# Scaling the second half of keys and queries one step later in the first four tiles, and squares ahead of a beta chain in the fifth

## The chip, the cores and the metric

The kernel runs on all 8 cores of one Trainium2 chip. Each core takes two of the sixteen sequences and runs the same program; the cores do not talk to each other. The metric is the time on the device in microseconds (us) of the slowest core.

## The reference, cut to what matters

```python
xn = layernorm(x)                                  # x: 16 x 2048 x 1024
q, k, v = xn @ Wq, xn @ Wk, xn @ Wv                # 16 heads of 64
beta = sigmoid(xn @ Wb + bb)                       # one per token and head
q, k = q / max(|q|, eps), k / max(|k|, eps)        # norm over each head's 64
scores = tril((q . k) * beta of the key)           # causal, no softmax
attn = (scores @ v) @ Wo
w = +1 where weights >= 0, else -1
ffn = clip((xn @ w.T) * scale + bias, -100, 100)
out = x + attn + ffn
```

## The kernel before, in words

A core works on 4096 tokens in 32 tiles of 128 (NTL). The attention is linear, so a tile needs scores only inside itself; all earlier tokens of its sequence are held in a 64 x 64 state per head, which lives in the PSUM bank pS. Every other result of TensorE (PE) goes to one of seven banks pB; a matmul group may claim a bank only when its earlier content has been read (claim waits on a count of the reader that bank_tables wrote down in advance).

The four first tiles (LEAD = 4) are worked on stage by stage, as the weights land: values of the four tiles (project "v"), the ffn product ("y"), the betas, then the keys of tiles 0 to 3, then the queries of tiles 0 to 3. From tile 4 on PE goes tile by tile. For tile 4 its order is beta logits, keys, queries, scores(0), values, context(0), ffn product, mix(0) (the product with Wo); for tile 5 it is beta logits, scores(1), keys and so on. Each key or query product of a tile has two halves of 512 columns (8 heads), each in a bank of its own.

The norm of a key half takes this path: ScalarE (ACT) squares the bank into the buffer sq (square, L528; two slots, so that square n waits until sum n-2 is done); VectorE (DVE) sums it by head (head_sums, L686); when both halves are summed DVE applies a lower bound (guard, L694); ACT computes ln and exp(-0.5 ln) (rk_of, L533 and L534); DVE multiplies that by beta (key_factor, L707); and DVE scales both halves out of their banks into kh (scaled, L699). Queries do the same with L539, L540 and no factor of beta. SyncE (SP) then transposes kh and qh to kT and qT by DMA, one transfer a tile. Only a scaled half gives its bank back.

Beta is computed from the logits that DVE copies to zb (logits, L681) and three steps of ACT (beta_of, L520 to L522).

Each engine follows its own order, written out by hand. DVE's after the scores of tile 0 are masked (L732) is: statistics of x tile 6 (stats, L649 to L652), shift(6) (L658), the eviction of tile 4's ffn product (ffn, L743), clip(4) (L747), mix(0) (L758), logits(5). The bank of ffn(4, 1) is claimed by the second half of scores(1), and the banks of mix(0) are claimed by the keys of tile 5. SP's queue in this stretch is: kT of tiles 0 to 3, qT(0), the transpose of xn tile 5, qT of tiles 1 to 3, the loads of x tiles 6 and 7, kT(4), qT(4). GpSimd (POOL) waits for qT(0) to land and then issues the eight loads of Wo (L908).

The order in DVE's first stages, for each key tile, is

```python
head_sums(ssk, t, n, 0)
head_sums(ssk, t, n + 1, 1)
n += 2
guard(ssk, t, n, guard_k)
key_factor(t)
keys(t)
```

Of the kernel before, what the change touches and what calls it, by code (L numbers as in the profile page):

```python
# [12 lines left out]
H = 16  # L13
# [8 lines left out]
LEAD = 4  # L22
# [3 lines left out]
KS = 5  # L26
QS = 4
# [108 lines left out]
def build_program(NB=2, L=2048):  # L136
# [33 lines left out]
    kh = nc.alloc_sbuf_tensor("kh", [128, KS * D], BF16)  # L170
    kT = nc.alloc_sbuf_tensor("kT", [128, KS * D], BF16)
    qh = nc.alloc_sbuf_tensor("qh", [128, QS * D], BF16)
# [19 lines left out]
    fk = nc.alloc_sbuf_tensor("fk", [128, 2 * H], F32)  # L192
    ssq = nc.alloc_sbuf_tensor("ssq", [128, 2 * H], F32)
    lnq = nc.alloc_sbuf_tensor("lnq", [128, 2 * H], F32)
    rq = nc.alloc_sbuf_tensor("rq", [128, 2 * H], F32)
# [54 lines left out]
    def slot(buf, t, n, c0=0, c1=D):  # L250
        return buf[:, (t % n) * D + c0:(t % n) * D + c1]

    def turns(t, n, first=0):

        return 16 * len(range(first + (t - first) % n, t + 1, n))

    def bank(key):
        return banks[bank_of[key]]

    def beta_count(t):  # L260
        return 1 if t < LEAD else t - LEAD + 2

    def last_in_batch(t):
        return t % CH == CH - 1
# [223 lines left out]
    def act_program(act):  # L488
        steps = [0]

        def settle(ins):

            steps[0] += 1
            ins.then_inc(act_step, 1)
            act.wait_ge(act_step, steps[0])
# [22 lines left out]
        def beta_of(t, c0, c1):  # L518
            act.wait_ge(frees["z_done"], beta_count(t))
            settle(act.activation(ez[:, c0:c1], zb[:, c0:c1], AF.Exp, scale=-1.0))  # L520
            settle(act.activation(lz[:, c0:c1], ez[:, c0:c1], AF.Ln, bias=1.0))
            act.activation(beta[:, c0:c1], lz[:, c0:c1], AF.Exp, scale=-1.0).then_inc(beta_done, 1)  # L522

        def square(key, n):
            act.wait_ge(bank_full, fill[key] + 1)
            if n >= 2:
                act.wait_ge(sum_done, n - 1)
            act.activation(sq[:, (n % 2) * 512:(n % 2 + 1) * 512], bank(key), AF.Square).then_inc(sq_done, 1)  # L528

        def rk_of(t):  # L530
            c = slice((t % 2) * H, (t % 2 + 1) * H)
            act.wait_ge(guard_k, t + 1)
            settle(act.activation(lnk[:, c], ssk[:, c], AF.Ln))  # L533
            act.activation(rk[:, c], lnk[:, c], AF.Exp, scale=-0.5).then_inc(rk_done, 1)  # L534
# [50 lines left out]
            n += 2  # L585
            rq_of(t)
        t = LEAD
        beta_of(t, (t % LEAD) * H, (t % LEAD + 1) * H)
        square(("k", t, 0), n)
        square(("k", t, 1), n + 1)  # L590
        rk_of(t)
        square(("q", t, 0), n + 2)
        square(("q", t, 1), n + 3)
# [49 lines left out]
    def dve_program(v):  # L643
# [39 lines left out]
        def head_sums(ss, t, n, j):  # L683
            c0 = (t % 2) * H + j * 8
            v.wait_ge(sq_done, n + 1)
            v.tensor_reduce(ss[:, c0:c0 + 8],  # L686
                            sq[:, (n % 2) * 512:(n % 2 + 1) * 512].rearrange("p (a c) -> p a c", c=DH),
                            AX.X, ALU.add).then_inc(sum_done, 1)

        def guard(ss, t, n, sem):  # L690

            c = slice((t % 2) * H, (t % 2 + 1) * H)
            v.wait_ge(sum_done, n)
            v.tensor_scalar(ss[:, c], ss[:, c], L2_EPS * L2_EPS, None, ALU.max).then_inc(sem, 1)  # L694

        def scaled(dst, key, by, name):
            c0 = (key[1] % 2) * H + key[2] * 8
            src = bank(key).rearrange("p (a c) -> p a c", c=DH)
            v.tensor_tensor(dst.rearrange("p (a c) -> p a c", c=DH), src,  # L699
                            by[:, c0:c0 + 8].unsqueeze(2).broadcast_to([128, 8, DH]),  # L700
                            ALU.mult).then_inc(frees[name], 1)

        def key_factor(t):
            c = slice((t % 2) * H, (t % 2 + 1) * H)
            v.wait_ge(rk_done, t + 1)
            v.wait_ge(beta_done, beta_count(t))
            v.tensor_tensor(fk[:, c], rk[:, c], beta[:, (t % LEAD) * H:(t % LEAD + 1) * H],  # L707
                            ALU.mult).then_inc(fk_done, 1)

        def keys(t):  # L710
            if t >= KS:
                v.wait_ge(kT_landed[t % KS], turns(t - KS, KS))
                v.wait_ge(state_full, t - KS - (t - KS) // CH + (0 if last_in_batch(t - KS) else 1))
            v.wait_ge(fk_done, t + 1)
            for j in range(2):
                scaled(slot(kh, t, KS, j * 512, j * 512 + 512), ("k", t, j), fk, "kh_done")

        def queries(t):
            v.wait_ge(rq_done, t + 1)
            if t >= QS:  # L720
                u = t - QS
                v.wait_ge(qT_landed[u % KS], turns(u, KS))
            for j in range(2):
                scaled(slot(qh, t, QS, j * 512, j * 512 + 512), ("q", t, j), rq, "qh_done")

        def mask_scores(t):
            for i in range(4):
# [73 lines left out]
        for t in range(LEAD):  # L801
            head_sums(ssk, t, n, 0)
            head_sums(ssk, t, n + 1, 1)
            n += 2
            guard(ssk, t, n, guard_k)
            key_factor(t)
            keys(t)
        for t in range(LEAD):
            head_sums(ssq, t, n, 0)
            head_sums(ssq, t, n + 1, 1)  # L810
            n += 2
            guard(ssq, t, n, guard_q)
            queries(t)
        t = LEAD
        logits(t)
        head_sums(ssk, t, n, 0)
# [3 lines left out]
        v.memset(pS[:, :], 0.0).then_inc(state_zero, 1)  # L820
        key_factor(t)
        keys(t)
        head_sums(ssq, t, n + 2, 0)
        head_sums(ssq, t, n + 3, 1)
        n += 4
        guard(ssq, t, n, guard_q)
        queries(t)
        mask_scores(0)
        stats(t + 2)
# [5 lines left out]
        for t in range(LEAD + 1, LEAD + 4):  # L835
            a, b = attended(t, NTL)
            logits(t)
            mask_scores(a)
            head_sums(ssk, t, n, 0)
            head_sums(ssk, t, n + 1, 1)  # L840
            guard(ssk, t, n + 2, guard_k)
            head_sums(ssq, t, n + 2, 0)
            key_factor(t)
            keys(t)
            head_sums(ssq, t, n + 3, 1)
            n += 4
            guard(ssq, t, n, guard_q)
            queries(t)
            mask_scores(b)
            stats(t + 2)  # L850
            shift(t + 2)
            mix(a)
            ffn(t, 0)
            ffn(t, 1)
            clip(t)
            mix(b)
# [124 lines left out]
    with nc.allow_low_precision(reason="bf16 matmul operand rounding"):  # L981
        with nc.Block() as block:
            block.tensor(pe_program)
            block.vector(dve_program)
            block.scalar(act_program)
            block.gpsimd(pool_program)
            block.sync(sp_program)
# [50 lines left out]
```

## Time and profile before

The median of three runs is 663.85 us (663.5 to 664.38). The profiled execution took 664.74 us; its slowest core, core 4, has a span of 663.1 us from the first to the last instruction, so 1.6 us lie around the span.

| | core 4 |
|---|---|
| PE busy | 632.3 us, 95% |
| DVE busy | 436.2 us, 66% |
| ACT busy | 255.8 us, 39% |
| POOL busy | 50.0 us, 8% |
| chain that ended last | PE 85%, DMA 5%, DVE 4%, issue 2%, ACT 1%, POOL 1% |
| spans of the 8 cores | 660.0 to 663.1 us |
| mean granted clock of TensorE | 0.987 to 0.992 of full speed |

How to read it: the busy share of an engine is an average over the whole span, while this change touches stages between 64 and 98 us. The chain that ended last tells which engine sets the time in each stretch. A time in a row is counted from the first instruction of its core. An instruction's duration includes its latency; two of the same kind in a row start closer together than that. In brackets stands the idle time of the engine ahead of the instruction and what ended it.

### The profile page before, as it was taken

The numbers are of one execution on the slowest core, as the hardware profiler recorded it, in microseconds if no ns is written. First come the engines' busy times: TensorE is split into PE (matmuls) and PEld (weight loads), VectorE is DVE, ScalarE is ACT, GpSimd is POOL, SyncE is SP. The second block draws the span as 40 slices with busy tenths as digits, with TensorE's granted clock in tenths as the row PEclk, the third lists the DMA queues.
The fourth block names the chain that finished last, engine by engine and source line by source line (L and its number), as shares of the span: only waits on it lengthen the run. The fifth ranks groups of instructions, "written<-read, shape, count | busy, mean of one in ns | idle before, by whom it ended". The sixth has DMA issues, their size and how long they took to land.

```text
span 663.1 us, 14385 instructions; the slowest of 8 cores (660.0 to 663.1 us)
## 1 busy us (share of the span) xinstructions
PE 632.3 (95%) x4832; PEld 306.4 (46%) x4832; DVE 436.2 (66%) x820; ACT 255.8 (39%) x599; POOL 50.0 (8%) x78
## 2 busy tenths in 40 slices
PE   2859979999999999999999999999999999999997
PEld 1314434444444444444444444444444444444443
DVE  4257777667666766666676667667666666766665
ACT  2303433433343344444344444433444443344331
POOL 5050020011010000000000000000000000000000
PEclk9879998999999999999999999999999999999999
DMA  8999898575576555656645565566556555544534
GB/s 186 211 265 174 119 136 202 110 178 118 121 176 111 118 110 125 142 128 128 112 116 112 131 138 128 128 112 123 105 126 134 136 128 111 122 103 96 109 83 112
DMA packets 117382, 88.26 MB, mean 133 GB/s; under 512 B 99648, under 2 KB 99648, under 8 KB 117312
## 3 DMA queue, kind: packets, MB, share of 16 engines
q1 hardware_dynamic: 106800, 58.22, 37.4%
q0 software_dynamic: 10512, 29.14, 25.9%
q8 instruction: 41, 0.67, 0.4%
q14 instruction: 29, 0.24, 0.1%
HBM read 55.12 MB, written 16.78 MB: 108 GB/s over the span
## 4 chain that ended last, share of the span: by engine, by line
PE 85%; DMA 5%; DVE 4%; issue 2%; ACT 1%; POOL 1%; DVEq 0%; ACTq 0%; POOLq 0%
PE pB L340 58%; PE pB L354 17%; DMA outt<-wfT 5%; PE pB L402 3%; PE pB L369 3%; PE pB L391 2%; PE pB L299 1%; PE pS L411 1%; DVE ssq L686 1%; DVE ssk L686 1%; PE pB L332 1%; DVE qh L699 1%; POOL Wv L895 1%; DVE sT L732 1%; ACT sq L528 1%
## 5 line engine op out<-in xcount | busy, mean ns | idle before, releaser
L354 PE MATMUL pB<-Wo,ctxT 128*128 128x512 bf16 x512 | 115.7, 379 | 0.7 <-ACT ctxT L550 0.5
L340 PE MATMUL pB<-Wq,xnT 128*128 128x512 bf16 x488 | 114.8, 380 | 0.0
L340 PE MATMUL pB<-Wk,xnT 128*128 128x512 bf16 x488 | 110.3, 380 | 0.0
L340 PE MATMUL pB<-Wv,xnT 128*128 128x512 bf16 x472 | 108.3, 383 | 0.2 <-DVE kh L699 0.2
L340 PE MATMUL pB<-Wf,xnT 128*128 128x512 bf16 x472 | 106.8, 379 | 0.0
L528 ACT ACTIVATE sq<-pB 128x512 f32<-128x512 f32 x126 | 74.6, 597 | 70.8 <-PE pB L340 66.5
L732 DVE TENSOR_TENSOR sT<-pB,mask 128x512 bf16<-128x512 f32 x128 | 79.2, 681 | 0.5 <-issue 0.2
L354 PEld LDWEIGHTS pB<-Wo,ctxT 128*128 128x128 bf16 x512 | 49.9, 98 | 60.7 <-issue 1.3
L340 PEld LDWEIGHTS pB<-Wv,xnT 128*128 128x128 bf16 x472 | 46.5, 99 | 57.1 <-issue 2.6
L686 DVE TENSOR_REDUCE ssq<-sq 128x8 f32<-128x512 f32 x64 | 43.4, 684 | 43.3 <-ACT sq L528 43.0
L340 PEld LDWEIGHTS pB<-Wf,xnT 128*128 128x128 bf16 x472 | 45.8, 98 | 54.5
L340 PEld LDWEIGHTS pB<-Wk,xnT 128*128 128x128 bf16 x488 | 45.4, 98 | 53.8
L340 PEld LDWEIGHTS pB<-Wq,xnT 128*128 128x128 bf16 x488 | 45.6, 98 | 52.3
L758 DVE TENSOR_TENSOR outt<-outt,pB 128x512 f32<-128x512 f32 x64 | 43.7, 687 | 35.5 <-PE pB L354 35.5
L911 POOL DMA_DIRECT2D outt<-x x31 | 26.7, 861 | 534.0 <-DVE outt L758 534.0
L686 DVE TENSOR_REDUCE ssk<-sq 128x8 f32<-128x512 f32 x64 | 43.4, 684 | 34.7 <-ACT sq L528 34.4
L699 DVE TENSOR_TENSOR qh<-pB,rq 128x512 bf16<-128x512 f32 x63 | 40.6, 686 | 25.0 <-ACT rq L540 25.0
L743 DVE TENSOR_TENSOR outt<-pB,bias_all 128x512 f32<-128x512 f32 x63 | 41.0, 686 | 8.6 <-PE pB L340 8.3
L520 ACT ACTIVATE ez<-zb 128x16 f32<-128x16 f32 (+1 forms) x29 | 6.3, 217 | 102.3 <-DVE zb L681 101.0
L545 ACT CAST vt<-pB 128x512 bf16<-128x512 f32 x63 | 36.1, 579 | 23.2 <-PE pB L340 21.6
L699 DVE TENSOR_TENSOR kh<-pB,fk 128x512 bf16<-128x512 f32 x63 | 40.6, 687 | 3.3
L511 ACT ACTIVATE xn<-xf,nmr,rstd 128x1024 bf16<-128x1024 f32 x28 | 34.7, 1240 | 15.4 <-DVE nmr L658 15.4
(83 smaller groups left out, 451.0 us busy)
## 6 DMA issues: line engine op xcount, KB each, us to landing
xf<-x SPq DMA_DIRECT2D x32, 512.0 KB, 4.8
outt<-x POOLq DMA_DIRECT2D x31, 512.0 KB, 6.4
out<-outt SPq DMA_DIRECT2D x31, 512.0 KB, 2.7
outt<-wfT POOLq DMA_DIRECT2D x8, 512.0 KB, 26.2
Wv<-wv POOLq DMA_DIRECT2D x8, 256.0 KB, 17.1
Wk<-wk POOLq DMA_DIRECT2D x8, 256.0 KB, 19.6
Wq<-wq POOLq DMA_DIRECT2D x8, 256.0 KB, 28.6
Wo<-wo POOLq DMA_DIRECT2D x8, 256.0 KB, 10.6
```

The lines of the kernel that those rows point to most:

```text
L340: ins = pe.matmul(b, slot(xnT, t, XTS, di * 128, di * 128 + 128), W[:, di * D + j * 512:di * D + j * 512 + 512], start=(di == 0), stop=(di ...
L354: ins = pe.matmul(b, slot(ctxT, t, CS, c * 128, c * 128 + 128), Wo[:, p * D + j * 512:p * D + j * 512 + 512], start=(c == 0), stop=(c == P ...
L369: ins = pe.matmul(into[h01][:, i * 128:(i + 1) * 128], kT[rows, c0:c0 + 128], qT[rows, c0:c0 + 128], start=True, stop=True)
L511: act.activation(slot(xn, t, XNS), slot(xf, t, XS), AF.Identity, bias=nmr[:, c:c + 1], scale=rstd[:, c:c + 1]).then_inc(affine, 1)
L528: act.activation(sq[:, (n % 2) * 512:(n % 2 + 1) * 512], bank(key), AF.Square).then_inc(sq_done, 1)
L545: act.copy(slot(vt, t, KS, j * 512, j * 512 + 512), bank(key)).then_inc(frees["v_ev"], 1)
L686: v.tensor_reduce(ss[:, c0:c0 + 8], sq[:, (n % 2) * 512:(n % 2 + 1) * 512].rearrange("p (a c) -> p a c", c=DH), AX.X, ALU.add).then_inc(su ...
L699: v.tensor_tensor(dst.rearrange("p (a c) -> p a c", c=DH), src, by[:, c0:c0 + 8].unsqueeze(2).broadcast_to([128, 8, DH]), ALU.mult).then_i ...
L732: v.tensor_tensor(sT[:, i * 512:(i + 1) * 512].rearrange("p (a c) -> p a c", c=TL), bank(key).rearrange("p (a c) -> p a c", c=TL), mask[:, ...
L743: v.tensor_tensor(o, bank(key), bias[:, j * 512:j * 512 + 512], ALU.add).then_inc(frees["y_ev"], 1)
L758: v.tensor_tensor(o, o, bank(key), ALU.add).then_inc(frees["w_add"], 1)
L911: pool.dma_start(slot(outt, t, OS), x_hbm[t * TL:(t + 1) * TL, :], accum_op=ALU.add).then_inc(x_added[t % OS], 16)
```

## The change

In DVE's order for the first four tiles, the second half of a tile's keys is no longer scaled right after the first. It is scaled in the next tile's turn, between that tile's guard and its factor; the last one goes behind the guard of the first query tile. For queries it is the same, and the last half stands ahead of logits(4). In ACT's order for tile 4 the two squares of the keys now stand ahead of the three steps of beta. keys and queries of all later tiles issue the same instructions as before, with the waits of the second half written out once more.

```diff
@@ act_program
         t = LEAD
-        beta_of(t, (t % LEAD) * H, (t % LEAD + 1) * H)
         square(("k", t, 0), n)
         square(("k", t, 1), n + 1)
+        beta_of(t, (t % LEAD) * H, (t % LEAD + 1) * H)
         rk_of(t)
@@ dve_program
-        def keys(t):
+        def keys_half(t, j):
             if t >= KS:
                 v.wait_ge(kT_landed[t % KS], turns(t - KS, KS))
                 v.wait_ge(state_full, t - KS - (t - KS) // CH + (0 if last_in_batch(t - KS) else 1))
             v.wait_ge(fk_done, t + 1)
-            for j in range(2):
-                scaled(slot(kh, t, KS, j * 512, j * 512 + 512), ("k", t, j), fk, "kh_done")
+            scaled(slot(kh, t, KS, j * 512, j * 512 + 512), ("k", t, j), fk, "kh_done")
...
+        def queries_half(t, j):
...
+        def keys(t):
+            keys_half(t, 0)
+            keys_half(t, 1)
+
+        def queries(t):
+            queries_half(t, 0)
+            queries_half(t, 1)
@@ the four key tiles, then the four query tiles
             guard(ssk, t, n, guard_k)
+            if t > 0:
+                keys_half(t - 1, 1)
             key_factor(t)
-            keys(t)
+            keys_half(t, 0)
         for t in range(LEAD):
             head_sums(ssq, t, n, 0)
             head_sums(ssq, t, n + 1, 1)
             n += 2
             guard(ssq, t, n, guard_q)
-            queries(t)
+            if t == 0:
+                keys_half(LEAD - 1, 1)
+            else:
+                queries_half(t - 1, 1)
+            queries_half(t, 0)
+        queries_half(LEAD - 1, 1)
         t = LEAD
         logits(t)
```

## Rows read from the trace of the kernel before

**Rows 1.** The spans of the cores, with the mean granted clock.
```profile
core 0: 662.7 us, clock 0.989
...
core 4: 663.1 us, clock 0.987
```

**Rows 2.** Timeline of PE, core 4: start, us, line, tiles, count, idle before.
```profile
88.11 3.61 PE L340 MATMUL pB<-Wk,xnT 128*128 128x512 bf16 x16
91.56 3.62 PE L340 MATMUL pB<-Wq,xnT 128*128 128x512 bf16 x16
...
98.86 0.40 PE L369 MATMUL pB<-qT,kT 64*128 64x128 bf16 x8 [3.35 <-DVE kh L699]
99.45 5.30 PE L340 MATMUL pB<-Wv,xnT 128*128 128x512 bf16 x16 [0.20 <-DVE kh L699]
...
105.38 0.57 PE L402 MATMUL pB<-sT,vt 128*64 128x128 bf16 x12 [0.40 <-DVE sT L732]
...
113.33 0.62 PE L369 MATMUL pB<-qT,kT 64*128 64x128 bf16 x16
113.89 3.63 PE L340 MATMUL pB<-Wk,xnT 128*128 128x512 bf16 x16
```

**Rows 3.** Timeline of DVE, core 4, in the key stage and the query stage.
```profile
69.68 0.18 DVE L694 TENSOR_SCALAR ssk<-ssk 128x16 f32<-128x16 f32 x1
70.65 0.17 DVE L707 TENSOR_TENSOR fk<-rk,beta 128x16 f32<-128x16 f32 x1 [0.79 <-ACT rk L534]
70.93 1.29 DVE L699 TENSOR_TENSOR kh<-pB,fk 128x512 bf16<-128x512 f32 x2
72.13 1.27 DVE L686 TENSOR_REDUCE ssk<-sq 128x8 f32<-128x512 f32 x2
...
81.15 0.17 DVE L694 TENSOR_SCALAR ssq<-ssq 128x16 f32<-128x16 f32 x1
82.05 1.29 DVE L699 TENSOR_TENSOR qh<-pB,rq 128x512 bf16<-128x512 f32 x2 [0.72 <-ACT rq L540]
```

**Rows 4.** Timeline of ACT, core 4, the second square of key tile 1.
```profile
67.50 0.60 ACT L528 ACTIVATE sq<-pB 128x512 f32<-128x512 f32 x1 [0.33 <-PE pB L340]
```

**Rows 5.** Timeline of DVE, core 4, from tile 4's logits to the masked scores of tile 0.
```profile
93.68 0.17 DVE L681 TENSOR_TENSOR zb<-pB,bb_all 128x16 f32<-128x16 f32 x1
...
96.78 0.18 DVE L694 TENSOR_SCALAR ssk<-ssk 128x16 f32<-128x16 f32 x1
...
98.02 1.29 DVE L699 TENSOR_TENSOR kh<-pB,fk 128x512 bf16<-128x512 f32 x2
...
102.77 2.47 DVE L732 TENSOR_TENSOR sT<-pB,mask 128x512 bf16<-128x512 f32 x4
```

**Rows 6.** Timeline of DVE, core 4, from the statistics of x tile 6 to mix(0).
```profile
107.61 0.69 DVE L649 BATCH_NORM_STATS2 bn<-xf 128x6 f32<-128x512 f32 x1 [2.37 <-DMA xf<-x]
...
110.48 1.28 DVE L743 TENSOR_TENSOR outt<-pB,bias_all 128x512 f32<-128x512 f32 x2
...
112.47 0.68 DVE L758 TENSOR_TENSOR outt<-outt,pB 128x512 f32<-128x512 f32 x1
```

**Rows 7.** Timeline of PE, core 0: the first keys of tile 5.
```profile
113.80 2.54 PE L340 MATMUL pB<-Wk,xnT 128*128 128x512 bf16 x11 [1.06 <-DVE outt L758]
```

**Rows 8.** Timeline of PE, core 6: the same matmuls.
```profile
112.17 3.40 PE L340 MATMUL pB<-Wk,xnT 128*128 128x512 bf16 x15 [0.59 <-DVE outt L758]
```

**Rows 9.** Timeline of POOL, core 4, the loads of Wo.
```profile
87.17 4.23 POOL L908 DMA_DIRECT2D Wo<-wo  x8 [43.80 <-DMA qT<-qh]
```

**Rows 10.** Timeline of SP's queue, core 4, the issue of qT(3).
```profile
93.83 7.79 SPq L940 DMA_TRANSPOSE qT<-qh  x1
```

**Rows 11.** DMA queues of core 4 from 96 to 98 us: packets, MB, share.
```profile
q0 software_dynamic: 201, 0.36, 95.1%
q1 hardware_dynamic: 201, 0.05, 18.4%
```

**Rows 12.** Core 4, 101 to 102 us: busy times, then granted clock, DMA, GB/s.
```profile
101.00:102.00 1.00, 1.00 (x3) 0.30 (x2) 0.44 (x1) 0.30 (x2) 0.00 (x0) 0.50 1.11 195
```

More of the change, by code:

```diff
@@ L714, in keys @@
             v.wait_ge(fk_done, t + 1)
-            for j in range(2):
-                scaled(slot(kh, t, KS, j * 512, j * 512 + 512), ("k", t, j), fk, "kh_done")
-        def queries(t):
+            scaled(slot(kh, t, KS, j * 512, j * 512 + 512), ("k", t, j), fk, "kh_done")
+        def queries_half(t, j):
             v.wait_ge(rq_done, t + 1)
@@ L722, in queries @@
                 v.wait_ge(qT_landed[u % KS], turns(u, KS))
-            for j in range(2):
-                scaled(slot(qh, t, QS, j * 512, j * 512 + 512), ("q", t, j), rq, "qh_done")
+            scaled(slot(qh, t, QS, j * 512, j * 512 + 512), ("q", t, j), rq, "qh_done")
+        def keys(t):
[4 more added lines that the diff above has]
+            queries_half(t, 1)
         def mask_scores(t):
```

## The prediction

> **What bounds the kernel now.** I read the spans of the cores first: core 4 is the slowest with 663.1 us, core 0 has 662.7 [rows 1], so two cores set the metric almost alike. The chain that ended last, in the page's part 4, is 85% PE, so the change can only win where PE waits. From 64 to 98 us that chain leaves PE and runs through DVE and ACT, though PE itself is full there: DVE has fallen behind, and PE pays at the end, in one place. At tile 4 the second half of scores(0) waits 3.35 us for the scaled keys of tile 4, and the values wait 0.20 us more [rows 2]. These 3.55 us are the whole prize.
>
> In the timeline of DVE the lag is seen to grow. One key tile takes 3.82 us: guard at 69.68, 0.79 us idle until ACT has the root, factor at 70.65, two scalings from 70.93, next sums at 72.13, 2.45 us after the guard; the two sums and the way to the next guard take the other 1.37 [rows 3]. PE delivers a tile's 16 matmuls in 91.56 - 88.11 = 3.45 us [rows 2]. For queries the idle time is 0.72 us and the period some 3.47 us, guard 81.15 to scaling 82.05 being 0.90 [rows 3]. So DVE loses on the keys and never catches up on the queries.
>
> Behind the stall I read on to the next place where PE depends on something that this chain does not move. That is x tile 6: DVE stands 2.37 us idle before its statistics at 107.61, for a DMA; the ffn eviction follows at 110.48 and mix(0) at 112.47, in DVE's fixed order [rows 6]. PE starts the keys of tile 5 at 113.89 on core 4 without a wait [rows 2], but on core 0 it has already waited 1.06 us for that same mix(0) [rows 7] and on core 6 0.59 us [rows 8]; cores 1 and 3 lie between these two.
>
> **The change, part by part.**
>
> *Scaling in the gap.* No instruction is added: the same halves are scaled, each some 0.60 us of DVE's time (two show as 1.29, and the next sum starts 1.20 after the first [rows 3]). The half now starts some 0.10 us behind the guard and is through at 0.70, while the factor can't start before 0.97 [rows 3]: it is wholly hidden by ACT's two steps, and ACT isn't delayed. For queries it is through at 0.70 against 0.90. So each tile would be 0.60 us shorter: keys 3.22, queries 2.87 us. Both are now under PE's 3.45, so PE becomes the supply. That limit is near already: the second square of key tile 1 waited 0.33 us for PE [rows 4]. Stepping through, with a sum 0.70 us behind its square and the guard 0.77 behind the second sum: the second square of a tile can start 0.31 us after PE leaves that tile, that is for the last query tile at 88.2; sums to 89.7 (guard); q(2,1) hidden; q(3,0) at 90.6, q(3,1) at 91.2, logits of tile 4 at 91.8 instead of 93.68 [rows 5]: 1.9 us earlier.
>
> *Squares ahead of beta.* PE leaves the keys of tile 4 at 91.56 [rows 2], so the second square can run at 91.87, second sum at 92.57, guard at 93.34 instead of 96.78 [rows 5]: 3.44 us earlier, of which 1.9 came from the first part and 1.5 from not waiting for the logits. The beta steps then run at 92.4 to 93.2 in ACT's idle time while DVE sums; the root is only due at 93.6 to 94.0, so their move costs nothing. Were the sums absent they would cost about 0.8 us. Keys of tile 4 are scaled at 98.02 - 3.43 = 94.6.
>
> *What was moved past what.* Each second half comes later by the next tile's sums: k(0,1) by 1.5 us, k(3,1) by 0.6, q(0,1) by 0.2 by the same stepping. kT transposes wait in SP's queue for it, but none is used before 95. The bank of k(3,1) is wanted by PE at 86, and it is scaled at 79.8. qT(0) comes 0.2 us later, and POOL's loads of Wo stand behind its landing at 87.17 [rows 9]; bounds 0 and 0.6. Thus nothing in the DMA stretch starts earlier for the change, save qT(3), by 1.9 us.
>
> *Where the stall goes.* Scores(0) would start its second half at 94.6 + 0.84 = 95.4, with no wait to speak of. Values: 96.0; their second half needs the bank of q(4,0), 1.2 us wait; masked scores come 3.43 us earlier than 102.77 [rows 5], so context(0) goes on at 101.95 instead of 105.38 [rows 2], and PE arrives at scores(1) at 109.9 instead of 113.33. There its second half claims the bank of ffn(4,1). DVE evicts that one behind the statistics of x tile 6. If x lands when it did, the second eviction starts at 110.48 + 0.60, and its bank is free at 111.9; the first half of mix(0) at 112.47 frees the next one at 113.3. The keys of tile 5 start at 113.3 to 113.5 instead of 113.89 on core 4, and at 113.6 to 113.8 on core 0, where they waited for just this. Of 3.4 us some 0.5 and 0.1 are left.
>
> *Does x come earlier?* Its load stands in SP's queue behind qT(3), whose issue took from 93.83 to 101.62 [rows 10]: it is held up by the queue, not by its start, so 1.9 us of earlier start are swallowed there. In the stretch in which Wo is loaded both queues moved 201 packets in 2 us [rows 11], so x gets through when Wo is done. I take a shift of 0 us; the bounds are +0.6 (the later qT(0)) and -1.9 (all of qT(3)'s lead comes through). The Trainium skill, page DMA: Bandwidth & Descriptors, section Queues, rings and completion order, says that an engine takes turns between the queues for which it has work; the equal counts agree. By it alone a transfer queued earlier could use turns earlier, which would give the -1.9.
>
> *The clock.* The values of tile 4, right behind the old stall, took 5.30 us for 16 matmuls [rows 2], and the granted clock was 0.50 from 101 to 102 us [rows 12], the lower level, 1.2 GHz. Full-speed work of the kind takes 3.45. That loss of 1.85 us cost nothing, since the masked scores came later still. In the changed kernel PE would wait at the end of scores(1): from 110.2 to 111.9 and, after 0.4 us of work, from 112.3 to 113.4 on core 4; on core 0, whose work before it is 1.2 us earlier, 109.0 to 112.2 and 112.5 to 113.6. That is as much idle time as before, at a place where nothing hides what follows: the keys and queries of tile 5 are PE-bound. I take 1.85 us; bounds 0 (the clock stays) and 3.7 (twice as long low). The Trainium skill, page TensorE: Matmul & The Clock Gate, section Why this matters for your kernels, warns of idle gaps of TensorE between bursts for this reason. It speaks against any change that moves a wait to a place where TensorE is the bound.
>
> **The sum.** From the keys of tile 5 on PE runs as before: 663.1 - 113.89 = 549.2 us. Core 4: 663.1 - 0.5 + 1.85 = 664.5. Core 0: 662.7 - 0.1 + 1.85 = 664.5. The slowest of them and of the cores behind them by about 1 us gets a little more by the scatter of the clock's loss: 664.6, so +1.5 us on the span of 663.1. The profiled run, 664.74, would be 666.2; it lies 0.9 above the median of 663.85, so the median becomes 665.3 us.
>
> **The rivals.** A measurement of this kernel can tell about 0.2%, 1.33 us.
>
> (a) The wait moves to x tile 6 and the clock's loss comes to lie on the path: 665.3 us, own range 664.5 to 666.7. For it: two shown cores that already wait there, and the 5.30 us. Chance 0.52.
>
> (b) The wait moves, but the clock stays up in tile 5, because the remaining waits are broken up by bits of work, or the earlier gap at the values takes the drop and shortens the later one. Then -0.1 to -0.5: 663.5 us, range 662.9 to 664.2. Chance 0.27.
>
> (c) Faster: x tile 6 lands earlier, since qT(3) is out of the way sooner. With all 1.9 us through, core 4's keys of tile 5 start 2.4 us earlier and core 0's 2.0; the leftover wait is under 2 us and the clock likely stays: 661.8 us. If x never mattered the full 3.43 come through: 660.4. It decides from 1.3 us of earlier landing. Against it: the 7.79 us of issue. Chance 0.17.
>
> (d) The gap isn't filled: the half scaled ahead of the factor delays it, because ACT's answer is quicker than the half. The rows give 0.70 against 0.97; were it 0.3 us late each tile, DVE would still be ahead of now, and the result is as in (b) or no change. Chance 0.04.
>
> **How the numbers follow.** Slower by over 0.2% (above 665.2) is some 0.8 of (a), with a little of a late x tile: 0.44. Within 0.2% is the rest of (a), (b) and (d): 0.39. Faster by over 0.2% is (c): 0.17. The range reaches from the upper part of (c) to (a) with a longer low clock on the slowest core: 662.3 to 666.9.
>
> **What would show it.** DVE's key tiles at PE's pace of 3.45 us, logits(4) near 91.8, keys of tile 4 scaled near 94.6, and no 3.35 us ahead of scores(0). Then in the PE waits: scores(1) and the keys of tile 5 waiting for outt (L743, L758), 3 to 4 us together; statistics of x tile 6 at the old time with 5 to 6 us idle of DVE before them; low granted clock from some 112 us on. The prediction is wrong if x tile 6's statistics start before 106.3 on core 4, or if the granted clock stays at 1.00 behind the new wait.

## The result and the profile after

The changed kernel takes 667.35 us, the median of 10 runs, against 664.06 us for the kernel before. The ratio is 1.0049 with a 95% interval of 1.0039 to 1.0059, so it is slower by some 3.3 us. (Executions in which a die ran disturbed are left out of every ratio and mean here; without them the median of the changed kernel is 666.94.) The direction and the place were forecast. The size was not: 665.3 us was predicted, and the range ended at 666.9.

The profiled execution took 665.47 us, less than any of the timed ones, so its rows show the mechanism better than the full size. The spans, the slowest two of them:

```profile
core 0: 663.9 us, clock 0.987
...
core 6: 663.9 us, clock 0.990
```

DVE on core 0, first in the key and query stages, then from the logits of tile 4 on:

```profile
69.01 0.17 DVE L694 TENSOR_SCALAR ssk<-ssk 128x16 f32<-128x16 f32 x1
69.12 0.69 DVE L699 TENSOR_TENSOR kh<-pB,fk 128x512 bf16<-128x512 f32 x1
69.97 0.17 DVE L707 TENSOR_TENSOR fk<-rk,beta 128x16 f32<-128x16 f32 x1 [0.16 <-ACT rk L534]
70.25 0.69 DVE L699 TENSOR_TENSOR kh<-pB,fk 128x512 bf16<-128x512 f32 x1
...
88.38 0.17 DVE L681 TENSOR_TENSOR zb<-pB,bb_all 128x16 f32<-128x16 f32 x1
...
91.18 1.29 DVE L699 TENSOR_TENSOR kh<-pB,fk 128x512 bf16<-128x512 f32 x2
...
107.34 0.69 DVE L649 BATCH_NORM_STATS2 bn<-xf 128x6 f32<-128x512 f32 x1 [8.94 <-DMA xf<-x]
```

The half that was moved fits between guard and factor, as computed: the factor's wait falls from 0.79 us [rows 3] to 0.16. The next lines of the story are on PE, core 0:

```profile
84.47 0.35 PE L332 MATMUL pB<-Wb,xnT 128*128 128x16 bf16 x8
84.68 3.61 PE L340 MATMUL pB<-Wk,xnT 128*128 128x512 bf16 x16
...
91.68 0.74 PE L369 MATMUL pB<-qT,kT 64*128 64x128 bf16 x16
...
95.56 1.89 PE L340 MATMUL pB<-Wv,xnT 128*128 128x512 bf16 x8 [1.06 <-DVE qh L699]
...
106.48 0.40 PE L369 MATMUL pB<-qT,kT 64*128 64x128 bf16 x8
111.63 0.61 PE L369 MATMUL pB<-qT,kT 64*128 64x128 bf16 x8 [4.75 <-DVE outt L749]
113.40 4.75 PE L340 MATMUL pB<-Wk,xnT 128*128 128x512 bf16 x15 [1.17 <-DVE outt L764]
```

All 16 matmuls of scores(0) now run in one piece: the 3.35 us of [rows 2] are gone. PE then does what it did before, up to 106.48, and stands for 4.75 and 1.17 us, waiting for outt. In the kernel before, core 0 had one wait there, of 1.06 us [rows 7]. Clock and chain close the picture. Each line of the windows gives a stretch, its length and the engines' busy times; the granted clock is the third number from the right:

```profile
109.00:111.00 2.00, 0.00 (x0) 0.00 (x0) 0.93 (x3) 1.06 (x3) 0.00 (x0) 0.57 0.49 108
113.50:116.00 2.50, 2.50 (x7) 0.82 (x7) 2.45 (x5) 0.65 (x3) 0.89 (x1) 0.50 1.13 116
116.50:120.00 3.50, 3.50 (x29) 1.54 (x30) 1.55 (x3) 1.19 (x2) 0.00 (x0) 1.00 1.00 228
```

It falls within the wait and is still at the lower level (1.2 GHz) for at least the first 2.6 us of tile 5's keys, on which the end depends. The chain that ended last, in order of time (start, us, what). In the kernel before, on core 4, it ran through DVE's scalings and masked scores into PE:

```profile
102.17 0.68 DVE qh L699
102.85 2.40 DVE sT L732 x4
105.38 0.57 PE pB L402 x11
```

In the changed kernel, on core 0:

```profile
86.39 0.70 DVE qh L699
87.15 1.44 SPq L953
88.67 11.36 SPq L953
100.13 7.04 DMA xf<-x
...
110.80 0.69 DVE outt L749
...
112.20 0.69 DVE outt L764
112.89 0.51 issue
113.40 4.75 PE pB L340 x15
```

This is the reading to take away: the time no longer runs through DVE's scalings but through SP's queue, with 11.36 us for the issue of qT(3) (8.73 on the same core before, 7.79 on core 4 [rows 10]) and 7.04 for the load of x tile 6.

### The profile page after: what moved, and what is told of

Its sections match the earlier page's. It is cut to its first block, busy times and chain, and to the rows that moved or that the text cites. A ratio compares the mean times of both kernels' runs of the same rounds, so it can differ in the third digit from the quotient of the medians.

```text
span 663.9 us, 14439 instructions; the slowest of 8 cores (658.1 to 663.9 us)
## 1 busy us (share of the span) xinstructions
PE 622.2 (94%) x4740; PEld 305.8 (46%) x4832; DVE 437.1 (66%) x820; ACT 256.4 (39%) x599; POOL 51.1 (8%) x78
## 4 chain that ended last, share of the span: by engine, by line
PE 83%; DMA 8%; DVE 2%; issue 2%; SPq 2%; POOL 1%; ACT 1%; DVEq 0%; ACTq 0%; POOLq 0%
PE pB L340 58%; PE pB L354 16%; DMA Wk<-wk 4%; DMA outt<-wfT 3%; PE pB L402 3%; PE pB L369 2%; SPq L953 2%; PE pB L391 2%; PE pS L411 1%; DMA xf<-x 1%; POOL Wv L908 1%; DVE outt L764 1%; PE pB L332 1%; PE pB L299 1%; POOL Wk L918 1%
## 5 line engine op out<-in xcount | busy, mean ns | idle before, releaser
L354 PE MATMUL pB<-Wo,ctxT 128*128 128x512 bf16 x486 | 114.3, 379 | 2.1 <-ACT ctxT L550 0.5
L340 PE MATMUL pB<-Wq,xnT 128*128 128x512 bf16 x439 | 107.7, 379 | 5.3 <-issue 4.1
L340 PE MATMUL pB<-Wv,xnT 128*128 128x512 bf16 x470 | 106.5, 379 | 1.5 <-DVE qh L699 1.1
```

Of the source, the lines that this page charges most:

```text
L340: ins = pe.matmul(b, slot(xnT, t, XTS, di * 128, di * 128 + 128), W[:, di * D + j * 512:di * D + j * 512 + 512], start=(di == 0), stop=(di ...
L354: ins = pe.matmul(b, slot(ctxT, t, CS, c * 128, c * 128 + 128), Wo[:, p * D + j * 512:p * D + j * 512 + 512], start=(c == 0), stop=(c == P ...
```

## The experiments

Three stretches carry the account; each is a mean over the eight cores of one profile, in us. "Wo to x": from POOL's first issue of Wo to DVE's statistics of x tile 6. "Logits to keys": from PE's beta logits of tile 4 to its keys of tile 5, with the largest core in brackets. "Keys to end": from there to the end of the core's span, in which a low clock or a later wait shows.

| kernel | ratio to before (95%) | Wo to x | logits to keys | keys to end |
|---|---|---|---|---|
| before | 1 | 20.95 | 26.51 (27.19) | 549.27 |
| changed | 1.0049 (1.0039 to 1.0059) | 21.86 | 27.37 (29.46) | 550.73 |
| changed, again | 1.0053 (1.0033 to 1.0073) | 21.20 | 26.55 (28.15) | 550.52 |
| halves only | 1.0023 (1.0005 to 1.0042) | 20.97 | 26.32 (27.08) | 549.59 |
| squares only | 1.0024 (0.9997 to 1.0051) | 21.45 | 26.69 (28.43) | 549.77 |
| changed, mix(0) lengthened | 1.0033 (1.0018 to 1.0048) | 21.70 | 27.59 (29.53) | 549.56 |
| changed, qT(3) held back | 1.0055 (1.0033 to 1.0076) | 21.72 | 27.27 (27.98) | 551.30 |
| changed, statistics late | 0.9959 (0.9946 to 0.9972) | 23.04 | 22.63 (22.80) | 550.56 |
| changed, x early | 0.9945 (0.9928 to 0.9963) | 13.14 | 22.63 (22.81) | 549.22 |
| the same, again | 0.9942 (0.9924 to 0.9960) | 13.24 | 22.80 (23.89) | 549.14 |
| before, x early | 0.9991 (0.9982 to 1.0000) | 16.91 | 26.18 (26.53) | 549.19 |
| changed, x early, statistics late | 0.9979 (0.9965 to 0.9993) | 22.43 | 22.98 (24.32) | 550.55 |
| changed, x tiles 6 and 7 early | 1.0005 (0.9993 to 1.0016) | 11.04 | 25.16 (27.46) | 549.16 |
| changed, x behind qT(0) | 1.0001 (0.9983 to 1.0019) | 13.78 | 24.98 (29.92) | 549.13 |

Where the statistics follow mix(0), or x is early, the first column no longer tells when x lands, but when DVE came to it. In all other rows DVE stands idle for x on every core, so there the column is the landing.

That keys to end shows the clock can be read from the windows of the 8 us behind the first keys of tile 5, here core 0 before and changed:

```profile
113.80:121.80 8.00, 7.84 (x79) 4.02 (x80) 5.60 (x13) 4.26 (x11) 0.89 (x1) 1.00 0.94 161
113.40:121.40 8.00, 7.84 (x72) 3.74 (x73) 4.29 (x10) 3.09 (x9) 0.89 (x1) 0.83 0.90 156
```

The granted clock is 1.00 on all eight cores before, and 0.74 to 0.83 in the changed kernel, 0.80 on the mean: 8 x 0.20 = 1.6 us of the clock are missing, where keys to end grew by 1.46 us.

A fourth stretch is left out of the table, the one from the start of a core's span to the logits of tile 4. It is 83.5 to 87.9 us over the cores before and 82.1 to 86.6 in the changed kernel, so it scatters by as much as the change moves, and it helps to choose the slowest core: core 4 was the slowest before with 87.91 us there, though its logits to keys, 25.98 us, were among the three shortest.

**Is x tile 6 the gate?** The load is issued ahead of qT(0):

```diff
+        load(LEAD + 2)
         turn_q(0)
         turn_x(LEAD + 1)
         for t in range(1, LEAD):
             turn_q(t)
-        load(LEAD + 2)
```

> The changed kernel, with the load of x tile 6 issued in SP's queue ahead of qT(0) instead of behind qT(3). My theory (the x tile is the gate, and the low clock behind the wait the loss): DVE's statistics follow the masked scores at once, the waits of PE for outt at scores(1) and at the keys of tile 5 (3.2 to 6.3 us together in the changed kernel) go, the clock stays up, and the whole 3.4 us of the earlier chain come through: about 660.6 us, ratio to before 0.995. Rival 1 (a later landing of Wo, kT or qT is the gate of the runs that were not profiled): PE then waits there and the time stays at 666 to 667. Rival 2 (something slows all later tiles): the time from the keys of tile 5 to the end is over 549.5 us and the total stays above before.

659.82 us, ratio 0.9945. The waits for outt are gone but for 0.16 us, and DVE doesn't idle ahead of its statistics; PE on core 6, the slowest of that execution:

```profile
108.27 0.35 PE L332 MATMUL pB<-Wb,xnT 128*128 128x16 bf16 x8
108.55 0.62 PE L369 MATMUL pB<-qT,kT 64*128 64x128 bf16 x16
109.33 3.40 PE L340 MATMUL pB<-Wk,xnT 128*128 128x512 bf16 x15 [0.16 <-DVE outt L764]
```

Keys to end is back at 549.22 us, so later tiles are not slower in the changed kernel, and rival 2 falls. From 1.0049 to 0.9945 the place of one load makes 6.9 us. The same move in the kernel before:

> The kernel before, with the load of x tile 6 issued ahead of qT(0). My theory: in this kernel the x tile costs only what core 0 and its like wait at the keys of tile 5 (0 to 1.1 us), so 663.2 to 664.0 us, ratio 0.9985 to 1.000. Rival (the early load by itself is what gives the gain in the other kernel, by relieving the DMA queues): as large a gain as there, ratio 0.995.

662.93 us, ratio 0.9991, as my theory said, with an interval that reaches 1. So the early load is worth some 0.1% at most by itself, since PE came to these banks late anyway, and 1% together with the change. And the change gives what it promised only with it: 662.93 - 659.82 = 3.1 us on the slowest core, 659.76 - 656.23 = 3.5 us on the mean core of the timed executions.

**Is it the DMA, or DVE's order?** Here the load stays late, and DVE's work on it moves:

```diff
         mask_scores(0)
-        stats(t + 2)
-        shift(t + 2)
         ffn(t, 0)
         ffn(t, 1)
         clip(t)
         mix(0)
+        stats(t + 2)
+        shift(t + 2)
```

> The changed kernel, with DVE's statistics and shift of x tile 6 moved behind mix(0), so that the ffn evictions and mix(0) no longer stand behind the wait for x; the load is as late as before. My theory: no PE wait at scores(1), total about 660.6 us if the later statistics do not delay the squares of tile 5 (ACT's order has the root of tile 6 ahead of beta and the squares of tile 5), otherwise a wait of 1 to 3 us at the keys' banks behind tile 5 and about 662 to 664 us. Rival 1 (the DMA traffic itself is the gate, not DVE's order): stays at 666 to 667 us.

660.88 us, ratio 0.9959. The late x hurts nobody by itself; it hurt because two evictions and mix(0) stood behind it. A wait of 1.41 us for qh stands instead at tile 5's second scores, on all eight cores, and shows in keys to end (550.56).

**What is the clock's share?** The second half of mix(0) is computed three times over into its bank:

```diff
-                for c in range(PAIRS):
+                for c in list(range(PAIRS)) * (3 if t == 0 and j == 1 else 1):
```

> The changed kernel, with the second half of mix(0) computed three times over into the same bank (16 more matmuls, 3.45 us of PE, the last pass gives the same result), ahead of the wait at scores(1). The x tile is as late as before. My theory: the waiting time is filled with work, the granted clock stays at 1.00 in tile 5, and the 1.7 to 3.4 us that the low clock cost on the path come back: about 664.5 us, ratio to before 1.000 to 1.002. Rival (the clock's loss is hidden or small and a still later x tile makes up the whole 3.3 us): no gain, 667 us, or more where a core did not wait as long as 3.45 us.

665.51 us, ratio 1.0033. On core 0 PE is busy to the edge of a shorter wait, and the clock stays up; PE's lines, then the window that had 0.50 above:

```profile
103.06 7.07 PE L354 MATMUL pB<-Wo,ctxT 128*128 128x512 bf16 x32
109.96 0.35 PE L332 MATMUL pB<-Wb,xnT 128*128 128x16 bf16 x8
110.24 0.40 PE L369 MATMUL pB<-qT,kT 64*128 64x128 bf16 x8
111.86 0.40 PE L369 MATMUL pB<-qT,kT 64*128 64x128 bf16 x8 [1.22 <-DVE outt L749]
113.47 2.75 PE L340 MATMUL pB<-Wk,xnT 128*128 128x512 bf16 x12 [1.21 <-DVE outt L764]
```

```profile
113.50:116.00 2.50, 2.50 (x12) 1.15 (x12) 2.50 (x6) 1.25 (x4) 0.89 (x1) 1.00 1.10 105
```

Sixteen more matmuls make the kernel faster, by some 0.0016 of 664 us, or 1.1 us. The intervals of the two ratios overlap, but the mean core of the timed executions says the same: it is 1.29 us over before in this set, and 2.71 in the set in which the changed kernel was run again. Keys to end falls from 550.73 to 549.56. Seven of eight cores keep the full clock in tile 5; in the changed kernel none did. But more than half of the loss is still there, against what I expected: it is in logits to keys, 27.59 us on the mean and 29.53 on the largest core, against 26.51 and 27.19 before.

**Each part alone.** The control for this set:

> The changed kernel once more, unaltered, as the reference for the three others of this set and as a second profile. Expected: ratio to before 1.005; from the first issue of Wo to the statistics of x tile 6 about 21.9 us on the mean of the cores (21.0 in the kernel before), if that lateness was no chance; if it was chance, 21.0 us.

666.80 us, ratio 1.0053; Wo to x 21.20 us, which decides neither for lateness nor for chance. Halves only (the diff is against the changed kernel):

```diff
-        square(("k", t, 0), n)
-        square(("k", t, 1), n + 1)
         beta_of(t, (t % LEAD) * H, (t % LEAD + 1) * H)
+        square(("k", t, 0), n)
+        square(("k", t, 1), n + 1)
```

> Only the halves moved; tile 4 has beta ahead of its squares, as before. My theory: DVE is 1.9 us early at the logits of tile 4, PE waits about 1.5 us at scores(0) and about 1.5 us less at scores(1) than in the changed kernel, the x tile as late as there (it hangs on the transposes of this part). Time 1.5 to 2.5 us over before, ratio 1.002 to 1.004. Rival (the loss comes from the wait alone, not from a later x tile): ratio 1.000 to 1.001.

665.40 us, ratio 1.0023. The wait at scores(0) is 1.48 us as expected, but x tile 6 isn't late here: 20.97 us behind Wo, so in this profile it doesn't hang on this part as I thought. Squares only is the first hunk of the change alone, on the kernel before:

> Only the two squares of tile 4 ahead of its beta steps; keys and queries scaled as before. The masked scores of tile 0 come some 1.6 us earlier, the transposes of tiles 0 to 3 not at all. My theory: the wait at scores(0) falls from 3.35 to about 1.8 us, the x tile is where it was (21.0 us behind the first issue of Wo), the new wait at outt is short and the clock's loss small: 0 to 0.7 us over before, ratio 1.000 to 1.001. Rival (every shortening of the old wait is paid back with interest by the clock): ratio 1.002 or more.

665.75 us, ratio 1.0024, with an interval that still holds 1. That is more than the 0.7 us that I expected, and it is not settled that it is a loss. The wait at scores(0) is 1.7 us on every core, near the 1.8 expected; Wo to x is 21.45. In both kernels PE's one long wait is cut in two, with some 13 us of PE's work in between. Core 6 of halves only:

```profile
93.17 0.40 PE L369 MATMUL pB<-qT,kT 64*128 64x128 bf16 x8 [1.48 <-DVE kh L699]
...
109.02 0.40 PE L369 MATMUL pB<-qT,kT 64*128 64x128 bf16 x8 [0.96 <-DVE outt L749]
110.42 3.61 PE L340 MATMUL pB<-Wk,xnT 128*128 128x512 bf16 x16 [1.00 <-DVE outt L764]
```

```profile
110.50:114.00 3.50, 3.50 (x17) 1.58 (x17) 3.44 (x7) 1.25 (x4) 0.89 (x1) 1.00 1.23 232
```

The clock was low behind the second wait on 2 of 8 cores for halves, 3 of 8 for squares, 8 of 8 and 7 of 8 in the two profiles of the changed kernel. The length of the waits alone doesn't tell which: with halves only, core 0 waited 0.92 and 1.00 us and had a granted clock of 0.79 in the 8 us that follow, while core 7 waited 1.15 and 1.00 us and had 1.00.

Taken over the timed executions of that set, the mean core has 659.89 us before, 660.32 with halves, 659.98 with squares, and 662.60 with both. So the mean core hardly tells either part from the kernel before; their ratios come from the slowest core, whose excess over the mean is 2.12 us before, 2.99 with halves and 3.72 with squares. A low clock on two or three of eight cores would look like this, but no run isolates it. Logits to keys, 26.32 and 26.69 us on the mean, shows next to no gain from either part against 26.51 before, and the two together put more idle time in one place.

**Does the earlier start of qT(3) make x late?**

```diff
         for t in range(1, LEAD):
+            if t == LEAD - 1:
+                sp.wait_ge(frees["kh_done"], 2 * LEAD + 1)
             turn_q(t)
```

> The changed kernel, with SP holding qT(3) back until the first half of tile 4's keys is scaled: its issue then starts about 8 us behind Wo's first one, not 4.6 (6.6 before). It asks whether the earlier start of qT(3) itself makes x tile 6 late. Theory A (qT(3) in the queue while Wo's transfers start up makes both slower): the x tile lands about 1 us earlier in reference to Wo, 20.9 us on the mean, and the time falls by 1 us or more against the changed kernel. Theory B (q1 is a backlog anyway, its start does not matter): 21.9 us as in the changed kernel, or a little more, and the same time, 1.005.

666.70 us, ratio 1.0055: theory B. The issue of qT(3) began at 93.25 us on core 0 and took 6.92 us, instead of 11.36 from 88.67 on. It ended 14.2 us behind Wo's first issue on the mean of the cores, against 14.9 in the changed kernel and 14.6 before, and x still landed 21.72 us behind it. Its start shows neither as a gain nor as a cause. The clock was low on all eight cores, which is the longest keys to end of the table.

**Looking for the better version.** Three more kernels, and the best one again. Both repairs together:

> The changed kernel with both repairs: the load of x tile 6 ahead of qT(0), and DVE's statistics of it behind mix(0). If each repair alone takes away the whole wait, the second adds nothing: ratio to before 0.994 to 0.995, as with the early load alone. If the load still comes late on some core in some execution, the second repair takes that off the slowest core: 0.993.

662.11 us, ratio 0.9979, worse than the early load alone, against what I expected; against the late statistics alone the intervals overlap. The late statistics bring their wait for qh with them (keys to end 550.55), and with the early load two cores wait for Wo, core 3 for 1.58 us and core 6 for 0.91. x tiles 6 and 7 both early:

> The changed kernel with the loads of x tiles 6 and 7 both ahead of qT(0). Tile 7 is wanted only one tile later, so I expect no further gain, 0.9945. It could be slower by up to 1 us where the second load pushes back qT(0), and with it the loads of Wo that mix(0) needs.

663.48 us, ratio 1.0005, 3.7 us worse than with tile 6 alone, where 1 us at most was expected. With the second load in front, qT(0) and so Wo come later (first issue 2.8 us behind the logits of tile 4 on the mean, 0.3 us ahead of them in the changed kernel), and six of eight cores wait for Wo. PE's rows on core 3:

```profile
102.73 0.81 PE L354 MATMUL pB<-Wo,ctxT 128*128 128x512 bf16 x3
106.01 4.56 PE L354 MATMUL pB<-Wo,ctxT 128*128 128x512 bf16 x13 [2.47 <-DMA Wo<-wo]
```

Behind qT(0) instead of ahead of it (load(LEAD + 2) one line lower than in the diff above):

> The changed kernel with the load of x tile 6 directly behind qT(0) in SP's queue, not ahead of it. POOL's loads of Wo start when qT(0) has landed, so they are not pushed back, while x is still queued ahead of the transposes that Wo's loads slow down. I expect no wait for outt and none for Wo on any core, the issue of Wo back at 0.4 us ahead of the beta logits of tile 4, and a ratio of 0.993 to 0.995. If the x tile now comes into Wo's stretch (statistics of x tile 6 after 101 us), it comes late and a wait of 1 us or more is back: 0.997 or more.

664.42 us, ratio 1.0001, a miss. Wo is issued as early as hoped on six of eight cores, and yet PE waits for it on five of these six, most on core 4, where the issue of qT(3) began only at 98.59. On the five the last of Wo's loads lands 22.1 to 25.7 us behind the first issue, on the other three cores 15.8 to 18.4, and in the changed kernel 17.4 to 19.4. The runs don't show why. Core 4:

```profile
105.50 0.38 PE L354 MATMUL pB<-Wo,ctxT 128*128 128x512 bf16 x1 [1.06 <-DMA Wo<-wo]
108.42 1.86 PE L354 MATMUL pB<-Wo,ctxT 128*128 128x512 bf16 x4 [2.54 <-DMA Wo<-wo]
110.83 3.77 PE L354 MATMUL pB<-Wo,ctxT 128*128 128x512 bf16 x9 [0.54 <-DMA Wo<-wo]
```

And the first version once more beside it:

> The same kernel as the early load of x tile 6 ahead of qT(0), run again beside the version behind qT(0). Expected: 0.9945 as the first time; if its first set was lucky with the loads of Wo, waits of PE for Wo of 1 to 2 us on some cores and 0.996 to 0.998.

660.17 us, ratio 0.9942. One core of eight waited 1.16 us for Wo. So the early load ahead of qT(0) is the best version found, 3.7 and 3.9 us below the kernel before by the two ratios, and it has little room: the landing of Wo stands next in line, as the two kernels above show.

## Why the prediction was wrong, step by step

*What bounds the kernel, and the prize.* Right. The wait at scores(0) went, and with x out of the way in both kernels the change gains 3.1 us on the slowest core and 3.5 on the mean core, near the 3.43 that the stepping gave.

*Scaling in the gap, squares ahead of beta, moves in SP's queue.* Right in the rows read. Keys of tile 4 are scaled 6.71 us behind PE's beta logits of tile 4 (91.18 - 84.47), and 6.70 to 6.71 on every core. Before it was 98.02 [rows 5] - 87.91 = 10.11 us on core 4, by this row of PE:

```profile
87.91 0.35 PE L332 MATMUL pB<-Wb,xnT 128*128 128x16 bf16 x8
```

So 3.40 us were won, where 3.43 were predicted. The second wait at the values was forecast as 1.2 us and was 1.06.

*Where the stall goes.* Right in kind: scores(1) and the keys of tile 5 wait for outt on every core of the profile. The size was put too narrowly: 3 to 4 us together were forecast, and it was 3.44 on core 4, but 5.92 on core 0 and 2.4 to 6.3 over the eight cores.

*Does x come earlier.* The direction was right, the chain above runs through qT(3)'s issue, and holding it back changed nothing. But this is the step that failed, in the sentence "I take a shift of 0 us", with +0.6 as its upper bound, and with it the term of the sum that rests on it, "Of 3.4 us some 0.5 and 0.1 are left". By that term logits to keys would be 0.1 to 0.5 us shorter. It was longer: by 0.86 and 0.04 us on the mean core in the two profiles of the changed kernel, and by 1.08 with the lengthened mix(0). On the largest core it was 29.46, 28.15 and 29.53 us against 27.19 before, 1.0 to 2.3 us more.

The landing scatters: Wo to x was 19.3 to 22.1 us over the cores before, and 19.9 to 23.6 in the changed kernel. Before, PE waited for outt on four of eight cores, by 1.06 us at most, and logits to keys lay between 25.95 and 27.19 us. In the changed kernel all eight wait, the keys of tile 5 start 5.7 to 6.1 us behind the statistics of x tile 6 on each, and the stretch runs from 25.18 to 29.46 us. So each core now passes its own landing on to its time, early or late. I took the one execution's values of two cores for fixed and gave the scatter 0.1 us.

*The clock.* Right in mechanism, a little too large: 1.85 us were taken, keys to end grew by 550.73 - 549.27 = 1.46 us on the mean core (1.25 in the second profile), and the lengthened mix(0) gave back about 1.1 us.

*The sum.* Over the timed executions of one set the mean core grew by 662.60 - 659.89 = 2.71 us, and the slowest core's excess over the mean by 0.46 (2.12 to 2.58). Of the 2.71 some 1.3 to 1.5 are the clock by keys to end. The rest, 1.2 to 1.4, is left for the x tile; this is a difference and not a measured stretch, and the two profiles show 0.86 and 0.04 of it. Rival (a) was the right one, and its own upper end, 666.7, was too low for the same reason. The sum named cores 4 and 0 as the slowest, and in the profile it was cores 0 and 6; over the timed executions the slowest core changes from one to the next, so that part could be neither right nor wrong.

What stays open: whether the x tile lands later on the mean because of the change. Wo to x is 21.86, 21.20, 21.72 and 21.70 us in four profiles with both parts, 20.97 and 21.45 with one, and 20.95 in the one profile of the kernel before; cores differ by more than that within each. The later qT(0), 0.25 us by the stretch from the logits to Wo's issue (0.52 us ahead before, 0.27 after), explains a part. Between the first pair of profiles, 0.3 us of the 0.91 lie in the end of qT(3)'s issue and 0.6 in the load's own time from issue to landing (6.1 us before, 6.7 changed, 6.2 changed again). What lengthens it was not tied to a cause.

## What to carry to other kernels

Before shortening a chain, look for the next thing that its consumer waits for, and ask what would move it: here a load behind a blocked queue made the cleverly filled gaps worth a loss, and one line in the load's place made them worth 0.55%. A wait isn't neutral when it moves: idle time in front of a stretch bound by TensorE can also lower the clock of that stretch, as it did on 15 of 16 cores in the two profiles here, while the old wait's low clock had been hidden. And where a new floor is a DMA landing that scatters from core to core, price the latest of eight cores, not the value of one.

## What the runs showed of the hardware

In these runs the issue of one transpose on SP's queue took 1.2 us for qT(0), ahead of Wo's loads, and much longer for qT(3), beside them: 6.7 to 9.3 us over the cores before, 8.4 to 11.9 in the changed kernel, 5.7 to 6.9 when it was held back. The end moved little: on the mean of the cores it came 14.6 us behind Wo's first issue before (14.5 on core 4, 101.62 - 87.17), 14.9 in the changed kernel and 14.2 held back. Starting it earlier bought nothing. The Trainium skill, page DMA: Bandwidth & Descriptors, section Queues, rings and completion order, says that a DMA engine takes turns between the queues it has work for, packet by packet; equal counts of 201 packets [rows 11] fit that, although Wo's queue moved 0.36 MB with them and the other 0.05 MB. So in that stretch the queue with the small packets got as many packets as the other and a seventh of its bytes.

The two orders of the load of x tile 6 and qT(0), neighbours on one queue, made 0.9942 or 1.0001. So which transfer is late, x or Wo, hung on the order of two neighbours here.
